# TensorE's projection, delta products and skip sums dealt out over the steps of a scan tile

## The chip, the cores and the metric

One core of a Trainium2 chip runs the whole program. The metric is device time in microseconds, the median of several runs; lower is better. In the text PE is TensorE, DVE is VectorE, ACT is ScalarE, POOL is GpSimd and SP is SyncE, which issues the DMAs.

## The reference

The model is one block of a hybrid network on x (8 images of 64 x 64 tokens, 96 channels). First a selective scan in four directions over each image, with 192 channels and 16 states per channel, then linear attention and a feed-forward layer. The part that the change touches is the scan:

```python
x_dbl = jnp.einsum('bkdl,kcd->bkcl', xs, x_proj_w)            # projection: 6 dt rows, 16 B, 16 C
dts, Bs, Cs = x_dbl[:, :, :6], x_dbl[:, :, 6:22], x_dbl[:, :, 22:]
delta = softplus(einsum('bkrl,kdr->bkdl', dts, dt_proj_w) + dt_proj_b)
def step(h, inp):                                             # over the 4096 tokens
    ul, dl, Bl, Cl = inp
    h = jnp.exp(dl[..., None] * A) * h + (dl * ul)[..., None] * Bl[:, :, None, :]
    return h, jnp.einsum('bkdn,bkn->bkd', h, Cl)
out_y = scan(step) + xs * Dk                                  # then y1 + y2 + y3 + y4 over the directions
```

Directions 1 and 3 read the image transposed (by columns), directions 2 and 3 backwards.

## The kernel before

Each image goes through a scan stage and then a stage for norm, gate, attention and feed-forward, in which the convolution of the next image is woven in. The program is written by hand for each engine, with semaphores; each engine takes its instructions in the order of the program, and that order is the whole schedule. There is no planner.

A scan stage has 16 tiles of 1024 tokens: direction k is tile.s // 4. In a tile there are 24 units. Units 0 to 15 (half 0) are the 16 states of channels 0 to 127; units 16 to 23 (half 1) hold two states each of the last 64 channels. The work of one unit goes over five engines:

- PE `spread_b` (L560) spreads the row B of a unit over 128 partitions into two of the PSUM banks 0 to 3, in bf16 (L567). It may do so when an earlier scan has read those banks (`scan_done`). Every fourth unit (u % 4 == 2) gets B by DMA and its product from POOL (`new_state`, L1357).
- DVE `mult` (L1133) multiplies it by delta times x, in place.
- ACT `decay` (L850, or L846 into PSUM for u % 4 == 2) makes exp(delta A).
- DVE `scan` (L1151) runs the recurrence over 1024 tokens into a ring of four states h. At a tile's end ACT `keep_states` (L852, L857) copies the last column of two states as the start of the same unit in the direction's next tile.
- POOL `product` (L1347) multiplies h by C, which a DMA has spread into a ring of eight.
- PE `sum_y` (L580) adds the product into y, PSUM banks 6 and 7: half 0 with an identity (L592), half 1 with a fold of 128 rows on 64 (L594). It comes 4 or 5 steps after the scan (`summed_at`). Unit 23 of a tile is summed in step 3 of the next tile, unit 0 in step 5.

y of a half starts from what is already there: `earlier_y` (L571, L577) multiplies the y of the other directions (for direction 0 the skip term, x times D) by an identity into the banks, with start=True, directly ahead of the half's first sum, after a wait until ACT has taken the half before out of the same banks (`take_y`, L859, L865; `y_taken`).

The next tile is prepared inside the current one. In PE's loop (L614) each step v is `step(v)`, that is a `spread_b` of a unit two or three ahead (after scan v; none where v % 4 == 1) and then the sums that are due, and behind it three blocks: `project` at v == 4 (four f32 matmuls over two banks, L532 and L534, two records each), `project_dt` of half 0 at v == 12 and of half 1 at v == 18 (four bf16 matmuls each, L548 and L549). All three use banks 4 and 5 (MB). What follows a block in another engine's program: ACT `take_projection` at v == 6 (L803), POOL `rests` after the product of unit 7 (L1317), ACT `middle` at v == 8 (L813), DVE `low` after scan 11 (L1100, L1103), ACT `softplus` at v == 14 and v == 19 (L818 to L825), DVE `finish_delta` half 0 before scan 18 and half 1 after scan 23 (L1106, L1115), POOL `delta_x` after products 18 and 23 (L1330). DVE's order in a group of four units from a is mult a, mult a+1, scan a, scan a+1, mult a+3, scan a+2, scan a+3 (L1155 on). SP's loop (L446) issues the loads of B and C by unit, and stores the next tile's B and C rows behind the load of unit 12.

Of the kernel before, what the change touches and what calls it, by code (L numbers as in the profile page):

```python
# [127 lines left out]
def bass_vmamba_attn_ffn(nc, x, out, w):  # L128
    with ExitStack() as ctx:
# [343 lines left out]
        def _(pe):  # L473
# [49 lines left out]
            def project(m, tile):  # L523

                if tile.s == 0:

                    pe.wait_ge(conv_act, m * PER["conv_act"] + 16)
                    pe.wait_ge(in_copied, m * PER["in_copied"] + 16)
                else:
                    pe.wait_ge(delta_ready, m * PER["delta_ready"] + tile.s * 2)  # L530
                for q in range(2):
                    pe.matmul(bank(MB + q), wx0[:, tile.k, :], tile_of(xa, slice(0, P), tile.k, tile.pos, q, 2),  # L532
                              start=True, stop=False)
                    mm = pe.matmul(bank(MB + q), wx1[:, tile.k, :],  # L534
                                   tile_of(xb, slice(0, DH), tile.k, tile.pos, q, 2), start=False, stop=True)
                mm.then_inc(proj_ready, 1)

            def project_dt(m, tile, half):


                if half == 0:
                    pe.wait_ge(stack_ready, m * PER["stack_ready"] + tile.s + 1)
                else:
                    pe.wait_ge(delta_ready, m * PER["delta_ready"] + tile.s * 2 + 1)
                rows, cols = slice(96, 96 + NDT), slice(half * P, (half + 1) * P)
                for q in range(2):
# [3 lines left out]
                mm.then_inc(dt_ready, 1)  # L550


            project(0, start)
            project_dt(0, start, 0)
            project_dt(0, start, 1)

            def image(b, more):
# [13 lines left out]
                def earlier_y(tile, half):  # L571
# [4 lines left out]
                    for q in range(2):  # L576
                        pe.matmul(ps[rows, YB + q, :], w_, tile_of(buf, rows, tile.k, tile.pos, q, 2),  # L577
                                  start=True, stop=False)

                def sum_y(tile, u):  # L580

                    half = half_of(u)
                    if u in (0, U0):
                        if tile.s * 2 + half > 0:
                            pe.wait_ge(y_taken, b * PER["y_taken"] + tile.s * 2 + half)
                        pe.sem_inc(passed, 1)
                        earlier_y(tile, half)
                    pe.wait_ge(p_done, b * PER["p_done"] + tile.s * U + u + 1)
                    for q in range(2):
                        p = cp[:, u % CR, q * T:(q + 1) * T]  # L590
                        if half == 0:
                            m = pe.matmul(bank(YB + q), ident[:, :], p, start=False, stop=(u == U0 - 1))  # L592
                        else:
                            m = pe.matmul(ps[0:DH, YB + q, :], fold[:, :], p, start=False, stop=(u == U - 1))  # L594
# [19 lines left out]
                for tile in tiles:  # L614
                    nxt = tiles[tile.s + 1] if tile.s + 1 < TILES else None
                    for v in range(U):
                        step(tile.s * U + v)
                        if nxt is not None:
                            if v == 4:
                                project(b, nxt)  # L620
                            if v == 12:
                                project_dt(b, nxt, 0)
                            if v == 18:
                                project_dt(b, nxt, 1)
                for v in range(UNITS, UNITS + 4):
                    step(v)

# [119 lines left out]
                if more:  # L747
                    project(b + 1, start)
                    project_dt(b + 1, start, 0)
                    project_dt(b + 1, start, 1)  # L750
# [9 lines left out]
        def _(act):  # L760
# [73 lines left out]
            def image(b, more):  # L834
# [46 lines left out]
                for tile in tiles:  # L881
                    nxt = tiles[tile.s + 1] if tile.s + 1 < TILES else None
                    prv = tiles[tile.s - 1] if tile.s else None
                    for v in range(U):
# [4 lines left out]
                        decays(tile.s * U + v + 2)  # L889
                        if v % 2 == 0:  # L890
                            t, u = unit(tile.s * U + v - 2)
                            if t is not None:
                                keep_states(t, u)
                        if nxt is not None:
                            if v == 6:
                                take_projection(b, nxt)
                            if v == 8:
# [3 lines left out]
                            if v == 19:  # L901
# [414 lines left out]
        def _(pool):  # L1316
# [22 lines left out]
            def image(b, more):  # L1339
# [20 lines left out]
                for tile in tiles:  # L1360
                    nxt = tiles[tile.s + 1] if tile.s + 1 < TILES else None
                    for v in range(U):
                        product(tile, v)
                        if nxt is not None:
                            if v == 7:
# [117 lines left out]
```

## Time and profile before

| | |
|---|---|
| median of 3 runs | 13719.75 us (13717.52 to 13731.08) |
| time of the profiled execution | 13707.5 us |
| span of its trace | 13705.5 us |
| busy: PE, DVE, ACT, POOL | 11116.7, 11354.5, 5608.2, 10094.0 us |
| mean granted TensorE clock | 0.866 |
| instructions | 105836 |

The first two engines and POOL are all busy for more than 70% of the span. Busy time of PE is not PE at its peak. A wait is shown as idle time of the waiting engine ahead of an instruction, with what released it. A clock of 1.0 is 2.4 GHz and 0.5 is 1.2 GHz.

### The profile page before, as it was taken

What the parts mean: (1) busy time and instruction counts of PE and PEld (TensorE: products, weight loads), DVE (VectorE), ACT (ScalarE), POOL (GpSimd) and SP (SyncE); (2) the same over time, 40 slices, a digit from 0 to 9 for tenths busy, and PEclk for the clock granted to TensorE, in tenths of its full rate; (3) what the DMA queues carried; (4) which work ended last, traced back from release to release, by engine and by line L of the source; (5) the groups of instructions that cost most, each with busy time, mean ns of one, the idle gap of its engine ahead of it and who ended that gap; (6) DMA issues with size and microseconds to landing.
All of it is one profiled execution on the core that took longest, in us unless ns stands there. A gap on an engine that the chain in (4) does not pass through costs nothing.

```text
span 13705.5 us, 105836 instructions
## 1 busy us (share of the span) xinstructions
PE 11116.7 (81%) x26416; PEld 4041.2 (29%) x26416; DVE 11354.5 (83%) x7614; ACT 5608.2 (41%) x6947; POOL 10094.0 (74%) x4420
## 2 busy tenths in 40 slices
PE   6888878888788887888878888788887888878887
PEld 2222332223322233222332223222242222422223
DVE  6888778887888878888788887888878888788886
ACT  3444444443444434444344443444434444344443
POOL 4888658885588856888468884688847888378884
PEclk8888888888888888888888888888888888888887
DMA  3556435554355533555335553455534555245552
GB/s 107 171 175 181 131 103 178 174 176 126 113 175 178 174 116 120 179 174 179 105 126 175 176 180 100 136 173 177 178 93 146 172 179 176 85 149 174 176 173 85
DMA packets 587164, 2078.46 MB, mean 152 GB/s; under 512 B 86860, under 2 KB 87404, under 8 KB 583334
## 3 DMA queue, kind: packets, MB, share of 16 engines
q1 hardware_dynamic: 586502, 2071.12, 49.8%
q8 instruction: 234, 3.83, 0.1%
q14 instruction: 428, 3.51, 0.1%
HBM read 2041.42 MB, written 29.36 MB: 151 GB/s over the span
## 4 chain that ended last, share of the span: by engine, by line
PE 45%; DVE 26%; issue 21%; ACT 3%; POOL 3%; DVEq 1%; DMA 0%; SPq 0%; POOLq 0%; ACTq 0%
DVE work L1151 17%; PE ps L592 11%; PE ps L594 7%; PE ps L567 5%; PE ps L577 5%; DVE ps L1133 4%; PE ps L534 3%; PE ps L532 3%; POOL work L1347 2%; ACT ps L846 2%; DVE ps L1093 2%; PE ps L665 1%; PE ps L664 1%; PE ps L649 1%; PE ps L548 1%
## 5 line engine op out<-in xcount | busy, mean ns | idle before, releaser
L1347 POOL TENSOR_TENSOR work<-work 128x1024 f32<-128x1024 f32 x3072 | 7301.9, 2398 | 1460.9 <-DVE work L1151 1414.8
L592 PE MATMUL ps<-work,ident 128*128 128x512 f32 x8192 | 4172.0, 643 | 0.0
L1151 DVE TENSOR_TENSOR_SCAN work<-work,carry,ps 128x1024 f32<-128x1024 f32 x1728 | 3975.0, 2328 | 2.8
L1133 DVE TENSOR_TENSOR ps<-both,ps 128x1024 f32<-128x1024 f32 x2304 | 2783.0, 1217 | 1215.8 <-PE ps L567 1207.5
L567 PE MATMUL ps<-stack,sel_b 96*128 96x512 bf16 x4608 | 1492.3, 408 | 2267.1 <-DVE work L1151 2236.5
L850 ACT ACTIVATE work<-both,a_neg 128x1024 f32<-128x1024 f32 x2304 | 2596.2, 1142 | 461.6 <-DVE work L1151 438.0
L846 ACT ACTIVATE ps<-both,a_neg 128x1024 f32<-128x1024 f32 x768 | 858.8, 1118 | 4108.3 <-DVE work L1151 4108.3
L592 PEld LDWEIGHTS ps<-work,ident 128*128 128x128 f32 x8192 | 1697.5, 208 | 1762.5 <-issue 1490.4
L594 PE MATMUL ps<-work,fold 128*64 128x512 f32 x4096 | 2207.5, 679 | 0.0
L1357 POOL TENSOR_TENSOR work<-both,work 128x1024 f32<-128x1024 f32 x768 | 1806.6, 2352 | 7.3 <-POOL both L1330 3.7
L567 PEld LDWEIGHTS ps<-stack,sel_b 96*128 96x128 bf16 x4608 | 313.1, 99 | 4085.0 <-DVE work L1151 3383.7
L1151 DVE TENSOR_TENSOR_SCAN work<-ps,carry,work 128x1024 f32<-128x1024 f32 x576 | 1353.0, 2349 | 104.3 <-ACT carry L857 83.2
L1383 POOL CAST work<-work 128x512 fp8e5<-128x512 f16 x192 | 116.9, 648 | 1713.7 <-DVE work L1284 1709.5
L1151 DVE TENSOR_TENSOR_SCAN work<-work,ps 128x1024 f32<-128x1024 f32 x576 | 1289.8, 2267 | 1.0
L594 PEld LDWEIGHTS ps<-work,fold 128*64 128x64 f32 x4096 | 556.4, 151 | 1407.1 <-issue 1216.1
L865 ACT COPY y<-ps 128x1024 f32<-128x1024 f32 (+1 forms) x256 | 375.0, 1465 | 894.3 <-PE ps L594 835.7
L823 ACT ACTIVATE dt<-ps 128x1024 f32<-128x1024 f32 x256 | 262.3, 1025 | 962.1 <-PE ps L549 962.1
L577 PE MATMUL ps<-y,ident 128*128 128x512 f32 (+1 forms) x768 | 655.2, 989 | 0.0
L1093 DVE SCALAR_TENSOR_TENSOR ps<-work,taps,ps 128x504 f32<-128x504 f32 (+2 forms) x640 | 462.7, 725 | 118.4 <-PE ps L516 55.2
L1319 POOL TENSOR_TENSOR dt<-proj,stack 108x1024 f32<-108x1024 f32 x128 | 273.2, 2134 | 324.8 <-ACT stack L811 322.9
L511 PE MATMUL ps<-padded,wconv 96*128 96x512 f32 x1024 | 496.8, 631 | 0.0
L1151 DVE TENSOR_TENSOR_SCAN work<-ps,work 128x1024 f32<-128x1024 f32 x192 | 439.5, 2289 | 37.2 <-ACT carry L857 30.9
(155 smaller groups left out, 8216.1 us busy)
## 6 DMA issues: line engine op xcount, KB each, us to landing
work<-bc SPq DMA_DIRECT2D x2560, 512.0 KB, 4.4
work<-bc SPq DMA_DIRECT2D x2560, 256.0 KB, 5.6
bc<-proj SPq DMA_DIRECT2D x128, 128.0 KB, 4.6
both<-in_x SPq DMA_DIRECT2D x8, 1536.0 KB, 9.6
work<-in_x SPq DMA_DIRECT2D x8, 1536.0 KB, 6.5
out<-y SPq DMA_DIRECT2D x8, 1536.0 KB, 5.1
y<-in_conv_w SPq DMA_DIRECT2D x1, 864.0 KB
sel_b<-in_sel_b SPq DMA_DIRECT2D x1, 576.0 KB
```

The lines of the kernel that those rows point to most:

```text
L511: mm = pe.matmul(bank(acc), wconv[:, tap, cols], xn[:, c * RT + dy:c * RT + dy + RT, dx:dx + WW], start=(tap == PE_TAPS[0]), stop=False)
L567: m = pe.matmul(bank(2 * x_pair(u) + q), sel_b[:, u, :], stack[0:96, tile.s % 2, q * T:(q + 1) * T], start=True, stop=True)
L577: pe.matmul(ps[rows, YB + q, :], w_, tile_of(buf, rows, tile.k, tile.pos, q, 2), start=True, stop=False)
L592: m = pe.matmul(bank(YB + q), ident[:, :], p, start=False, stop=(u == U0 - 1))
L594: m = pe.matmul(ps[0:DH, YB + q, :], fold[:, :], p, start=False, stop=(u == U - 1))
L846: act.activation(pair(2 * x_pair(u)), src, ACT.Exp, scale=scale).then_inc(dp_ready, 1)
L850: act.activation(da[:, v_index(u) % DR, :], src, ACT.Exp, scale=scale).then_inc(da_ready, 1)
L1093: dve.scalar_tensor_tensor(out=dst, in0=src, scalar=taps[:, t, tap:tap + 1], in1=dst, op0=ALU.mult, op1=ALU.add).then_inc(conv_tap, 1)
L1133: dve.tensor_tensor(x_, du[:, half_of(u), :], x_, ALU.mult).then_inc(mult_done, 1)
L1151: dve.tensor_tensor_scan(scan_order(h[:, u % HR, :], tile.k), scan_order(decay, tile.k), scan_order(new, tile.k), 0.0 if tile.first else c ...
L1347: pool.tensor_tensor(c_, h[:, u % HR, :], c_, ALU.mult).then_inc(p_done, 1)
L1357: pool.tensor_tensor(x_, du[:, half_of(u), :], x_, ALU.mult).then_inc(xp_ready, 1)
```

## The change

PE: `project` and `project_dt` take a list of their matmuls and can be issued in parts. The projection's first two matmuls now stand behind steps 0 and 2 and the other two behind step 4; the delta products of half 0 behind steps 12 and 13, those of half 1 behind step 20. `earlier_y` no longer starts the bank: the first unit's sum has start=True, and the two matmuls of `earlier_y` are added in between, one bank at a time: half 0 behind steps 8 and 10, half 1 behind step 22 and behind step 1 of the next tile. ACT copies the carried states ahead of the decays of the same step, takes `middle` one step later (9) and the second `softplus` three steps later (22). POOL computes `rests` after the product of unit 8.

```diff
--- before.py
+++ after.py
@@ -520,39 +520,48 @@
             group_stats(0)
             conv(0, range(16))
 
-            def project(m, tile):
-
-                if tile.s == 0:
+            def project(m, tile, pieces):
+
+                if 0 not in pieces:
+                    pass
+                elif tile.s == 0:
 
                     pe.wait_ge(conv_act, m * PER["conv_act"] + 16)
                     pe.wait_ge(in_copied, m * PER["in_copied"] + 16)
                 else:
                     pe.wait_ge(delta_ready, m * PER["delta_ready"] + tile.s * 2)
-                for q in range(2):
-                    pe.matmul(bank(MB + q), wx0[:, tile.k, :], tile_of(xa, slice(0, P), tile.k, tile.pos, q, 2),
-                              start=True, stop=False)
-                    mm = pe.matmul(bank(MB + q), wx1[:, tile.k, :],
-                                   tile_of(xb, slice(0, DH), tile.k, tile.pos, q, 2), start=False, stop=True)
-                mm.then_inc(proj_ready, 1)
-
-            def project_dt(m, tile, half):
-
-
-                if half == 0:
+                for piece in pieces:
+                    q = piece // 2
+                    if piece % 2 == 0:
+                        pe.matmul(bank(MB + q), wx0[:, tile.k, :],
+                                  tile_of(xa, slice(0, P), tile.k, tile.pos, q, 2), start=True, stop=False)
+                    else:
+                        mm = pe.matmul(bank(MB + q), wx1[:, tile.k, :],
+                                       tile_of(xb, slice(0, DH), tile.k, tile.pos, q, 2), start=False, stop=True)
+                if 3 in pieces:
+                    mm.then_inc(proj_ready, 1)
+
+            def project_dt(m, tile, half, parts):
+
+
+                if 0 not in parts:
+                    pass
+                elif half == 0:
                     pe.wait_ge(stack_ready, m * PER["stack_ready"] + tile.s + 1)
                 else:
                     pe.wait_ge(delta_ready, m * PER["delta_ready"] + tile.s * 2 + 1)
                 rows, cols = slice(96, 96 + NDT), slice(half * P, (half + 1) * P)
-                for q in range(2):
+                for q in parts:
                     src = stack[rows, tile.s % 2, q * T:(q + 1) * T]
                     pe.matmul(bank(MB + q), wdt1[rows, tile.k, cols], src, start=True, stop=False)
                     mm = pe.matmul(bank(MB + q), wdt2[rows, tile.k, cols], src, start=False, stop=True)
-                mm.then_inc(dt_ready, 1)
-
-
-            project(0, start)
-            project_dt(0, start, 0)
-            project_dt(0, start, 1)
+                if 1 in parts:
+                    mm.then_inc(dt_ready, 1)
+
+
+            project(0, start, range(4))
+            project_dt(0, start, 0, range(2))
+            project_dt(0, start, 1, range(2))
 
             def image(b, more):
 
@@ -568,14 +577,13 @@
                                       stack[0:96, tile.s % 2, q * T:(q + 1) * T], start=True, stop=True)
                     m.then_inc(b_ready, 1)
 
-                def earlier_y(tile, half):
+                def earlier_y(tile, half, q):
 
                     rows = slice(0, DH) if half else slice(0, P)
                     buf, w_ = ((xb if half else xa, dskip[rows, half, rows]) if tile.k == 0
                                else (y1 if half else y0, ident[rows, rows]))
-                    for q in range(2):
-                        pe.matmul(ps[rows, YB + q, :], w_, tile_of(buf, rows, tile.k, tile.pos, q, 2),
-                                  start=True, stop=False)
+                    pe.matmul(ps[rows, YB + q, :], w_, tile_of(buf, rows, tile.k, tile.pos, q, 2),
+                              start=False, stop=False)
 
                 def sum_y(tile, u):
 
@@ -583,15 +591,13 @@
                     if u in (0, U0):
                         if tile.s * 2 + half > 0:
                             pe.wait_ge(y_taken, b * PER["y_taken"] + tile.s * 2 + half)
-                        pe.sem_inc(passed, 1)
-                        earlier_y(tile, half)
                     pe.wait_ge(p_done, b * PER["p_done"] + tile.s * U + u + 1)
                     for q in range(2):
                         p = cp[:, u % CR, q * T:(q + 1) * T]
                         if half == 0:
-                            m = pe.matmul(bank(YB + q), ident[:, :], p, start=False, stop=(u == U0 - 1))
+                            m = pe.matmul(bank(YB + q), ident[:, :], p, start=(u == 0), stop=(u == U0 - 1))
                         else:
-                            m = pe.matmul(ps[0:DH, YB + q, :], fold[:, :], p, start=False, stop=(u == U - 1))
+                            m = pe.matmul(ps[0:DH, YB + q, :], fold[:, :], p, start=(u == U0), stop=(u == U - 1))
                     m.then_inc(y_summed, 1)
 
                 def step(v):
@@ -613,17 +619,28 @@
                 spread_b(start, 1, None)
                 for tile in tiles:
                     nxt = tiles[tile.s + 1] if tile.s + 1 < TILES else None
+                    prv = tiles[tile.s - 1] if tile.s else None
                     for v in range(U):
                         step(tile.s * U + v)
+                        if prv is not None and v == 1:
+                            earlier_y(prv, 1, 1)
                         if nxt is not None:
+                            if v in (0, 2):
+                                project(b, nxt, (v // 2,))
                             if v == 4:
-                                project(b, nxt)
-                            if v == 12:
-                                project_dt(b, nxt, 0)
-                            if v == 18:
-                                project_dt(b, nxt, 1)
+                                project(b, nxt, (2, 3))
+                            if v in (12, 13):
+                                project_dt(b, nxt, 0, (v - 12,))
+                            if v == 20:
+                                project_dt(b, nxt, 1, range(2))
+                        if v in (8, 10):
+                            earlier_y(tile, 0, (v - 8) // 2)
+                        if v == 22:
+                            earlier_y(tile, 1, 0)
                 for v in range(UNITS, UNITS + 4):
                     step(v)
+                    if v == UNITS + 1:
+                        earlier_y(tiles[-1], 1, 1)
 
 
                 pe.wait_ge(y_taken, b * PER["y_taken"] + 2 * TILES)
@@ -745,9 +762,9 @@
                                           start=(m_ == 0), stop=(m_ == HM - 1))
                     m.then_inc(f2_ready, 1)
                 if more:
-                    project(b + 1, start)
-                    project_dt(b + 1, start, 0)
-                    project_dt(b + 1, start, 1)
+                    project(b + 1, start, range(4))
+                    project_dt(b + 1, start, 0, range(2))
+                    project_dt(b + 1, start, 1, range(2))
 
                     pe.wait_ge(f_rounded, b * PER["f_rounded"] + 8)
 
@@ -886,19 +903,19 @@
                             take_y(prv, 1)
                         if v == 20:
                             take_y(tile, 0)
-                        decays(tile.s * U + v + 2)
                         if v % 2 == 0:
                             t, u = unit(tile.s * U + v - 2)
                             if t is not None:
                                 keep_states(t, u)
+                        decays(tile.s * U + v + 2)
                         if nxt is not None:
                             if v == 6:
                                 take_projection(b, nxt)
-                            if v == 8:
+                            if v == 9:
                                 middle(b, nxt)
                             if v == 14:
                                 softplus(b, nxt, 0)
-                            if v == 19:
+                            if v == 22:
                                 softplus(b, nxt, 1)
                 take_y(tiles[-1], 1)
 
@@ -1362,7 +1379,7 @@
                     for v in range(U):
                         product(tile, v)
                         if nxt is not None:
-                            if v == 7:
+                            if v == 8:
                                 rests(b, nxt)
                             if v == 18:
                                 delta_x(b, nxt, 0)
```

## Rows read from the trace of the kernel before

**Rows 1.** The page's groups of instructions (part 5): VectorE's scans and products

```profile
L1151 DVE TENSOR_TENSOR_SCAN work<-work,carry,ps 128x1024 f32<-128x1024 f32 x1728 | 3975.0, 2328 | 2.8
L1133 DVE TENSOR_TENSOR ps<-both,ps 128x1024 f32<-128x1024 f32 x2304 | 2783.0, 1217 | 1215.8 <-PE ps L567 1207.5
```

**Rows 2.** Waits, longest in total: who waited for whom, us, times, longest

```profile
DVE work L1151 <- ACT carry L857: 114.1, 471, 0.3
```

**Rows 3.** One scan stage: us, busy (x) of PE, PEld, DVE, ACT, POOL; clock

```profile
1885.00:3301.00 1416.00, 1138.25 (x2449) 373.16 (x2450) 1252.00 (x716) 593.96 (x678) 1236.51 (x524) 0.88 0.59 176
```

**Rows 4.** Timeline, TensorE, first 31 us of tile 5, image 1

```profile
2327.99 0.61 PE L567 MATMUL ps<-stack,sel_b 96*128 96x512 bf16 x2 [1.71 <-DVE work L1151]
2328.52 5.36 PE L594 MATMUL ps<-work,fold 128*64 128x512 f32 x12
2333.93 0.60 PE L567 MATMUL ps<-stack,sel_b 96*128 96x512 bf16 x2
...
2336.33 0.61 PE L567 MATMUL ps<-stack,sel_b 96*128 96x512 bf16 x2
...
2341.11 1.88 PE L532 MATMUL ps<-xa,wx 128*128 128x512 f32 x2
...
2348.93 3.79 PE L577 MATMUL ps<-y,ident 128*128 128x512 f32 x4
2352.54 1.90 PE L592 MATMUL ps<-work,ident 128*128 128x512 f32 x4
2354.27 0.60 PE L567 MATMUL ps<-stack,sel_b 96*128 96x512 bf16 x2
2354.71 1.88 PE L592 MATMUL ps<-work,ident 128*128 128x512 f32 x4
```

**Rows 5.** Timeline, VectorE, the same 31 us

```profile
2336.03 2.33 DVE L1133 TENSOR_TENSOR ps<-both,ps 128x1024 f32<-128x1024 f32 x2
...
2354.90 1.23 DVE L1133 TENSOR_TENSOR ps<-both,ps 128x1024 f32<-128x1024 f32 x1 [6.11 <-PE ps L567]
2357.06 1.23 DVE L1133 TENSOR_TENSOR ps<-both,ps 128x1024 f32<-128x1024 f32 x1 [0.92 <-PE ps L567]
```

**Rows 6.** Timeline, VectorE: product of unit 8 in first and last tile that have it

```profile
204.33 1.23 DVE L1133 TENSOR_TENSOR ps<-both,ps 128x1024 f32<-128x1024 f32 x1 [6.74 <-PE ps L567]
...
13366.33 1.23 DVE L1133 TENSOR_TENSOR ps<-both,ps 128x1024 f32<-128x1024 f32 x1 [6.07 <-PE ps L567]
```

**Rows 7.** Timeline, TensorE, tile 1 of image 1: operands read contiguously

```profile
1988.23 1.02 PE L532 MATMUL ps<-xa,wx 128*128 128x512 f32 x2
...
1992.35 1.98 PE L577 MATMUL ps<-xa,dskip 128*128 128x512 f32 x4
```

**Rows 8.** Timeline, TensorE, tile 5 of image 1, steps 18 and 19

```profile
2395.10 1.88 PE L592 MATMUL ps<-work,ident 128*128 128x512 f32 x4
2396.91 0.38 PE L548 MATMUL ps<-stack,padded 26*128 26x512 bf16 x1
...
2397.88 0.60 PE L567 MATMUL ps<-stack,sel_b 96*128 96x512 bf16 x2
```

**Rows 9.** Timeline, VectorE, the same tile, steps 20 and 24

```profile
2398.52 1.23 DVE L1133 TENSOR_TENSOR ps<-both,ps 128x1024 f32<-128x1024 f32 x1 [0.56 <-PE ps L567]
...
2410.10 1.20 DVE L1115 SCALAR_TENSOR_TENSOR both<-dt,ps 128x1024 f32<-128x1024 f32 x1
```

**Rows 10.** Timeline, TensorE, tile 3 of image 1: twelve sums at the lower clock

```profile
2144.08 7.06 PE L594 MATMUL ps<-work,fold 128*64 128x512 f32 x12
```

**Rows 11.** Busy us by stretch, and granted clock: those twelve, and twelve of tile 5

```profile
2144.00:2151.00 7.00, 7.00 (x13) 1.94 (x12) 6.76 (x4) 3.32 (x4) 6.76 (x4) 0.76 0.36 118
...
2328.00:2334.00 6.00, 5.95 (x15) 1.73 (x16) 5.76 (x4) 3.42 (x5) 5.74 (x4) 1.00 0.57 170
```

**Rows 12.** Timeline, ScalarE, tile 5 of image 1, steps 22 and 23

```profile
2404.27 1.12 ACT L846 ACTIVATE ps<-both,a_neg 128x1024 f32<-128x1024 f32 x1 [1.18 <-DVE work L1151]
...
2406.54 1.15 ACT L850 ACTIVATE work<-both,a_neg 128x1024 f32<-128x1024 f32 x1
```

## The prediction

> **What bounds the kernel now.** I read the page's groups first. DVE is the busiest engine, and two of its lines carry a tile: 24 scans of about 2.33 us and 18 products of 1.22 us [rows 1]. It never idles for long ahead of a scan, but it waits 1215.8 us ahead of the products, nearly all of it for PE's `spread_b`, L567 [rows 1]. The list of waits adds 114.1 us ahead of scans, 471 times, for ACT's copy of a carried state [rows 2]. One scan stage has 1252 us of DVE in 1416, and 1237 of POOL [rows 3]. So DVE sets the pace, POOL has little more room than DVE, and PE (1138) is late only because its queue is in order.
>
> Then the timeline, PE against DVE, in tile 5. PE starts the spread of unit 8 at 2354.27 and DVE's product starts 0.63 us later, after 6.11 us of idle time [rows 4, 5]. Ahead of that spread PE never stops: the projection from 2341.11, `earlier_y` from 2348.93, the sum of unit 0 from 2352.54 [rows 4]. The second product then idles 0.92 us: the sum of unit 1 stands between two spreads, and spread, sum and result take longer than one product [rows 4, 5]. Adding up the idle time ahead of each product by its place in the tile, over the 128 tiles, I get (us): unit 8, 556 (120 tiles, first and last in [rows 6]); unit 9, 111; unit 21, 227; units 16 and 17, 206; unit 5, 52; unit 1, 46. What remains lies in smaller places.
>
> **Prices.** A projection matmul (two records) costs 7.82/4 = 1.96 us where the next tile's direction is transposed, from 2341.11 to 2348.93 [rows 4], and (1992.35 - 1988.23)/4 = 1.03 us where it is contiguous [rows 7]. `earlier_y` for one bank costs 3.61/2 = 1.80 us strided [rows 4] and 1.98/2, about 0.95 us, contiguous [rows 7]. A unit's sum takes about 1.72, as from 2352.54 to 2354.27 [rows 4]; a spread 0.44 to the next instruction and 0.63 to the product. A loose matmul can't be cheaper than in a row, and at the lower clock a contiguous one may cost up to twice as much; I take the price in a row. The Trainium skill's page "TensorE: Matmul & The Clock Gate" (section Back-to-back issue gap) gives some 216 ns for 512 columns at full clock. The two bf16 records of a spread agree with it; by it a projection matmul of two records would be 0.43 us, and the new delay below some 130 us instead of 490. The rows of f32 and strided operands say otherwise, so the sum goes by them.
>
> **Removed: the lump ahead of unit 8.** At step 4 two projection matmuls are left, then the sum of unit 0. From scan 4's end: spread 0.5, 2 x 1.96, sum 1.72, result 0.63, about 6.8 us; the product is due after scan 5, product 7, scans 6 and 7, some 8.0 us. So it is on time, and so is unit 9 by a small margin. Both waits go, 667 us. `earlier_y` of half 0 at steps 8 and 10 hides: at step 10 DVE has `low` in the group, which gives 1.25 us. I leave 30 us for what is late there.
>
> **Added: a lump in the first group.** This speaks against the change. After scan 0 PE already has the spread of unit 3 and then 12 records of sums in a row (units 19, 20, 21), and reaches the spread of unit 4 at 2333.93, just as scan 2 ends; after the sum of unit 22 it starts the spread of unit 5 at 2336.33, which is only 0.2 us early for the product that starts at 2337.15 (the second of the pair at 2336.03) [rows 4, 5]. The change puts one projection matmul behind step 0, one bank of the previous tile's `earlier_y` behind step 1 and another projection matmul behind step 2. None has idle time to lie in before unit 5, so it is late by p + y + p - 0.2. Per tile: 2.8 us in tiles 1, 2, 9, 10; 4.6 in 3, 4, 11, 12 (projection strided); 5.5 in 5, 6, 13, 14 (both strided); 3.7 in 7 and 8; 1.6 in 15, none in 0. That is 60.8 us an image, 486 in all. Bounds: nothing if the late records overlap fully, 486 + 204 if each tile also has a low clock there.
>
> **Moved: delta products of half 1.** At step 18 they take 0.97 us between the sum of unit 14 and the spread of unit 21, to 2397.88, and that product idles 0.56 at full clock [rows 8, 9], 1.9 on average. Without them full clock gives no wait; with the lower clock 1.3 us remains. I take 80 us of the 227. At step 20 they lie behind the spread of unit 23, which is enough in time. ACT's second softplus now ends some 4.7 us after scan 21 (a decay, a decay of the next tile, exp and log of about 1.05 each, from 2404.27 and 2406.54 on [rows 12]) against 5.9 us for DVE to get to `finish_delta` at 2410.10 [rows 9]: hidden, margin 1.2 us; without it each us late is paid in each tile. Dealing half 0 over steps 12 and 13 changes nothing, since both parts stand ahead of the spread of unit 16: units 16 and 17 keep 42 us at full clock, and I take 130, as less idle time ahead of step 12 should lower the clock less often. `earlier_y` at step 22 delays the spread of unit 1 of the next tile by 0.3 us where it is strided; with some low clock I take 80 against 46.
>
> **The clock.** In tile 3 the same twelve records take 7.06 us instead of 5.36, at a granted 0.76 instead of 1.00, after 1.71 us of idle time [rows 4, 10, 11]. One such low stretch costs 1.7 us. It hits the first group in about 6 of 15 tiles, so I add 82.
>
> **Moved on ACT and POOL.** The carried state is copied ahead of the decay; the wait for the decay itself stays, so 471 times 0.1 of 0.24 us goes: 48 us off. `rests` one product later and `middle` one step later still end 1.5 us ahead of `low`. The wait of `take_projection` ends earlier, SP's store behind unit 12 waits for nothing new, and the loads of C for units 5 to 7 that follow the late sums are issued some 5 us later but needed 9 us after that: nothing. No instruction is added; the first sum only carries a start flag.
>
> **Sum.** Waits for PE: 486 + 30 + 80 + 130 + 80 + 82 = 888 against 1207.5, so 320 off; with ACT's 48, 368. The profiled span of 13705.5 becomes about 13338, its run 13340. The median is 12 us above the profiled run, so 13352; I say 13355.
>
> **The rivals.**
> - **The clock stays up.** PE's work is more even, its lower clock almost goes. Then the waits are 486 + 42 + 25 = 553, and the time is 13720 - 654 - 48, about 13020. For it: the low stretches follow idle stretches [rows 10]. Against: the steps with only a spread and a sum stay, and the new hole at steps 18 to 22 is larger. The Trainium skill says the same of the clock (the page above, What's actually happening): it is low by default, and activity raises it. Chance 0.14.
> - **Slower: low clock where PE is now late.** Taking `earlier_y` out of step 21 leaves PE more idle at steps 20 to 22, and the low stretches that follow fall on steps 23 to 1, where each us reaches DVE. Two more of 1.7 us in 120 tiles are 408 us: waits 1296, time about 13760. It decides from 3.3 us a tile above my sum. For it: [rows 10] is just that place. Against: PE works without a stop from step 22 on. Chance 0.12.
> - **The second softplus is late.** A margin of 1.2 us is lost to take_y or a low clock, and DVE waits 0.7 us more in 120 tiles: 13440. For it: three steps later in a full queue. Chance 0.13.
> - **The lump isn't the cause.** The sum of unit 0 waits for `y_taken`, and unit 8 stays as late as now, with the new delay on top: 13355 + 637, about 13990. Against: PE has no idle time there [rows 4]. Chance 0.04.
>
> **Numbers.** Forecast 13355, chance 0.57. The range 13130 to 13640 takes in half of the gain by the clock and, upward, the softplus and one low stretch more in each tile; about 0.08 lies below and 0.12 above. A measurement of this kernel can tell 0.2%, 27 us, from no change. Faster 0.81, within 0.2% 0.05, slower 0.14.
>
> **What would show it.** Right: idle ahead of unit 8's product gone, idle ahead of units 4 and 5 of 2.5 to 5.5 us a tile, more in transposed directions; the wait for L857 gone, about 0.14 us ahead of each fourth scan left; unit 21 at most 1.3. The forecast is wrong if L1133's wait for L567 stays above 1100 us or falls below 600, or if L1115 waits for L825.

## The result, and the profile after

The changed kernel takes 14585.1 us against 13718.6, a ratio of 1.0627 (95% interval 1.0609 to 1.0646). I had forecast 13355, that is a gain of 2.7%. It is 6.3% slower.

The page of the changed kernel, its groups of instructions: DVE's scans and products, as in [rows 1], and a third line, which no term of the forecast prices.

```profile
L1168 DVE TENSOR_TENSOR_SCAN work<-work,carry,ps 128x1024 f32<-128x1024 f32 x1728 | 3975.7, 2329 | 2.8
L1150 DVE TENSOR_TENSOR ps<-both,ps 128x1024 f32<-128x1024 f32 x2304 | 2790.5, 1219 | 1425.8 <-PE ps L576 1419.5
...
L1120 DVE TENSOR_TENSOR stack<-dt,stack 38x1024 bf16<-38x1024 f32 x128 | 828.9, 6476 | 110.7 <-ACT stack L833 106.9
```

Scans and products take what they took [rows 1]. The products wait 1425.8 us instead of 1215.8, where I had forecast some 890. And L1120, which is `low`, has a mean of 6476 ns. Before, the same 128 instructions had a median of 1257 ns and took 163.4 us in all (L1103). So 666 of the 875 us by which the span grew are in one instruction a tile that runs five times as long, and 210 in waits. A longer instruction is no idle time, so no list of waits shows it; DVE's busy time does, 12033.7 us instead of 11354.5.

One scan stage of the changed kernel (columns as in group 3), to be read beside [rows 3]: 1530 us instead of 1416, with more busy DVE and less busy POOL.

```profile
1984.00:3514.00 1530.00, 1180.20 (x2448) 380.13 (x2447) 1334.60 (x716) 592.80 (x679) 1220.11 (x524) 0.86 0.54 163
```

Timeline of the changed kernel around `low` in tile 5 of image 1: first DVE, then POOL.

```profile
2508.04 2.32 DVE L1168 TENSOR_TENSOR_SCAN work<-work,carry,ps 128x1024 f32<-128x1024 f32 x1
2510.39 6.63 DVE L1120 TENSOR_TENSOR stack<-dt,stack 38x1024 bf16<-38x1024 f32 x1
2517.06 2.36 DVE L1150 TENSOR_TENSOR ps<-both,ps 128x1024 f32<-128x1024 f32 x2
```

```profile
2504.55 2.14 POOL L1336 TENSOR_TENSOR dt<-proj,stack 108x1024 f32<-108x1024 f32 x1
2506.65 7.00 POOL L1364 TENSOR_TENSOR work<-work 128x1024 f32<-128x1024 f32 x3
2513.60 2.35 POOL L1374 TENSOR_TENSOR work<-both,work 128x1024 f32<-128x1024 f32 x1
```

POOL works without a hole from 2504.55 to 2515.95: `rests` (L1336), three products (L1364), a new state (L1374). `low` ends 1.07 us after that, a little less than the 1.25 us that it takes before. The kernel before, the same tile, DVE and then POOL (L1347 is `product`, L1357 a new state):

```profile
2368.76 1.25 DVE L1103 TENSOR_TENSOR stack<-dt,stack 38x1024 bf16<-38x1024 f32 x1
```

```profile
2366.56 5.66 POOL L1347 TENSOR_TENSOR work<-work 128x1024 f32<-128x1024 f32 x2 [1.28 <-DVE work L1151]
2372.18 2.34 POOL L1357 TENSOR_TENSOR work<-both,work 128x1024 f32<-128x1024 f32 x1
```

There POOL was up to date. Its next product needed scan 11, which ended as `low` began, and `low` came in between; the two products take 5.66 us instead of 4.67, so POOL paid 1 us and DVE none.

The waits by place, added up from the timeline as for the forecast (us over all tiles; "low free" is experiment 4 below, in which `low` has one SBUF operand; the 30 us of the forecast were for the y of half 0 at steps 8 and 10, which stand ahead of the spreads of units 12 and 13):

| before product of unit | before | forecast | after | low free |
|---|---|---|---|---|
| 1 | 46 | 80 | 183 | 194 |
| 4 and 5 | 52 | 568 | 580 | 589 |
| 8 and 9 | 667 | 0 | 130 | 128 |
| 16 and 17 | 206 | 130 | 374 | 193 |
| 21 | 227 | 80 | 129 | 77 |
| 0 and 13 | 14 | 30 | 25 | 50 |
| sum | 1212 | 888 | 1421 | 1231 |

### The profile page after: what moved, and what is told of

The parts are those of the page before. It is cut to its first block, busy times and chain, and to the rows that moved or that the text cites. A ratio compares the mean times of both kernels' runs of the same rounds, so it can differ in the third digit from the quotient of the medians.

```text
span 14580.2 us, 105828 instructions
## 1 busy us (share of the span) xinstructions
PE 11430.6 (78%) x26416; PEld 4078.7 (28%) x26416; DVE 12033.7 (83%) x7614; ACT 5587.1 (38%) x6947; POOL 9974.3 (68%) x4420
## 4 chain that ended last, share of the span: by engine, by line
PE 43%; DVE 27%; issue 23%; ACT 5%; DVEq 1%; POOL 0%; SPq 0%; DMA 0%; ACTq 0%; POOLq 0%
DVE work L1168 18%; PE ps L598 12%; PE ps L600 10%; PE ps L576 6%; DVE ps L1150 3%; PE ps L585 3%; ACT ps L863 3%; PE ps L539 2%; PE ps L536 2%; DVE stack L1120 2%; DVE ps L1110 2%; PE ps L682 1%; PE ps L681 1%; ACT work L867 1%; ACT dt L840 1%
## 5 line engine op out<-in xcount | busy, mean ns | idle before, releaser
L1364 POOL TENSOR_TENSOR work<-work 128x1024 f32<-128x1024 f32 x3072 | 7180.6, 2357 | 2462.8 <-DVE work L1168 2376.4
L598 PE MATMUL ps<-work,ident 128*128 128x512 f32 x8192 | 4464.8, 679 | 0.0
L1150 DVE TENSOR_TENSOR ps<-both,ps 128x1024 f32<-128x1024 f32 x2304 | 2790.5, 1219 | 1425.8 <-PE ps L576 1419.5
L576 PE MATMUL ps<-stack,sel_b 96*128 96x512 bf16 x4608 | 1584.1, 430 | 2822.0 <-DVE work L1168 2791.0
L598 PEld LDWEIGHTS ps<-work,ident 128*128 128x128 f32 x8192 | 1790.7, 221 | 1990.1 <-issue 1765.4
L600 PE MATMUL ps<-work,fold 128*64 128x512 f32 x4096 | 2325.2, 705 | 0.0
L1374 POOL TENSOR_TENSOR work<-both,work 128x1024 f32<-128x1024 f32 x768 | 1806.2, 2352 | 7.5 <-DMA work<-bc 3.7
L1120 DVE TENSOR_TENSOR stack<-dt,stack 38x1024 bf16<-38x1024 f32 x128 | 828.9, 6476 | 110.7 <-ACT stack L833 106.9
L585 PE MATMUL ps<-y,ident 128*128 128x512 f32 (+1 forms) x768 | 625.5, 901 | 0.0
L1336 POOL TENSOR_TENSOR dt<-proj,stack 108x1024 f32<-108x1024 f32 x128 | 272.9, 2132 | 319.6 <-ACT stack L828 319.6
```

Of the source, the lines that this page charges most:

```text
L576: m = pe.matmul(bank(2 * x_pair(u) + q), sel_b[:, u, :], stack[0:96, tile.s % 2, q * T:(q + 1) * T], start=True, stop=True)
L598: m = pe.matmul(bank(YB + q), ident[:, :], p, start=(u == 0), stop=(u == U0 - 1))
L600: m = pe.matmul(ps[0:DH, YB + q, :], fold[:, :], p, start=(u == U0), stop=(u == U - 1))
L1120: dve.tensor_tensor(stack[rows, tile.s % 2, :], rest[rows, :], stack[rows, tile.s % 2, :], ALU.subtract).then_inc(stack_ready, 1)
L1150: dve.tensor_tensor(x_, du[:, half_of(u), :], x_, ALU.mult).then_inc(mult_done, 1)
L1364: pool.tensor_tensor(c_, h[:, u % HR, :], c_, ALU.mult).then_inc(p_done, 1)
```

## The experiments

Theory A: `low` waits until POOL runs out of ready work, and the place of `rests` decides whether POOL has a backlog then. Rivals: TensorE's new order, or ACT's copies, slow it.

**1. `rests` and `middle` back, the dealing kept** (5 runs).

```diff
-                            if v == 9:
+                            if v == 8:
                                 middle(b, nxt)
...
-                            if v == 8:
+                            if v == 7:
                                 rests(b, nxt)
```

> Edit: the changed kernel with POOL's rests back behind the product of unit 7 and ACT's middle back at step 8; all of PE's dealing stays. In the changed kernel DVE's low (the subtraction into stack) takes 6.48 us on average instead of 1.28, 666 us in all, and each of its long instances ends about 1.1 us after a run of POOL instructions that follow each other without a hole. Theory A (low has to wait for POOL to run out of ready work, and it is the place of rests that gives POOL a backlog at that moment): low is back at 1.25 to 1.35 us, the wait of the products of units 16 and 17 falls from 374 to about 200 us since TensorE no longer idles at the lower clock behind low, and the time is 14585 - 666 - 170 = about 13750. Rival B (low is slowed by what TensorE now does at that time, the earlier_y of step 10 or the spreads that read the same tile): low stays at 6 us or more and the time within 50 us of 14585.

Measured 14184.2 us, ratio 1.035 (1.0336 to 1.0364): 401 us less than the changed kernel, half of the fall that I expected. The line of `low` by its durations (ns, min/median/max) says why:

```profile
L1120 DVE TENSOR_TENSOR stack<-dt,stack x128: 1222/1316/7377, 161.0 to 13783.7; 38x1024 bf16<-38x1024 f32 x128
```

The median is 1.3 us again, but 48 of 128 are near 7 us. They are those that prepare tiles 2, 3 and 8 to 11 of each image; all 128 together take 434 us. POOL has a backlog there even with `rests` in its old place. The two kinds are told apart by POOL alone: ahead of the 72 short ones inside the scan stages, the POOL instruction under way had begun after 0.3 to 1.2 us of idle time, ahead of each of the 48 long ones after none. The kernel before (120 short, idle time of 0.7 to 1.3 us) and the changed kernel (120 long, none) show the same. So the cause holds, and my price for undoing it didn't. The dealing has a part of its own: before, POOL idled 414 us over all tiles ahead of product 8, while DVE waited for the spread of unit 8, and here it idles 1 us there. That this pause was what kept POOL up to date in those six tiles is argued, not tested alone. Units 16 and 17 fell from 374 to 310 us only.

**2. `rests` alone back** (one run).

> Edit: the changed kernel with POOL's rests alone back behind the product of unit 7; ACT's middle stays at step 9. Theory A: low back at about 1.3 us, time within 40 us of the run with both moved back (about 13750), since the place of POOL's work decides and not ACT's. Rival (ACT's later copies into stack are what low collides with): low stays above 5 us and the time near 14580.

14194.3 us, `low` 452 us in all, median 1.32: ACT's copies have no part in it. `low` is long in 51 tiles. The time was not the expected 13750, for the reason of experiment 1.

**3. The kernel before, with this one number changed** (4 runs).

```diff
-                            if v == 7:
+                            if v == 8:
                                 rests(b, nxt)
```

> Edit: the kernel before with one number changed: POOL's rests behind the product of unit 8 instead of 7. TensorE's order, and so its load, is that of before. Theory A: low takes 5 to 7 us in 120 tiles, which adds 480 to 690 us, plus up to 170 us of lower clock behind it: 14200 to 14580. Rival B (TensorE's work is what slows low): low stays at 1.3 us and the time within 30 us of 13719.

14373.9 us, ratio 1.0487 (1.0471 to 1.0503), `low` 813 us in all:

```profile
L1103 DVE TENSOR_TENSOR stack<-dt,stack x128: 1222/6634/7147, 159.9 to 14016.6; 38x1024 bf16<-38x1024 f32 x128
```

TensorE's order is untouched. One step's delay of one POOL instruction costs the kernel before 668 us, where the whole change costs 866; 649 of the 668 are in `low`. The waits for TensorE do not grow as I had allowed for: units 16 and 17 wait 298 us instead of 206, but all products together 1199 instead of 1207.5.

**4. The changed kernel, `low` with one SBUF operand** (5 runs). The outputs are not those of the reference: the third part of the split is left out of B and dt.

```diff
-                dve.tensor_tensor(stack[rows, tile.s % 2, :], rest[rows, :], stack[rows, tile.s % 2, :],
+                dve.tensor_tensor(stack[rows, tile.s % 2, :], rest[rows, :], pair(MB, 96 + R)[rows, :],
```

> Edit: the changed kernel, only low's second operand is read from the PSUM banks 4 and 5 (the projection, in f32) instead of from stack in SBUF, so low has one SBUF input. The third part of the split of B and dt is then not what it was, which changes values and no other work. Theory A in its sharper form (two SBUF inputs need the SBUF read interface that POOL's instructions hold): low takes about 1.2 us although POOL has the same backlog, time about 13750. Rival C (any vector instruction at that place waits for POOL, or for the write into stack): low stays above 5 us, time within 60 us of 14585.

13760.4 us, ratio 1.0037 (1.0023 to 1.005). The line of `low`, then DVE and POOL at one of them:

```profile
L1120 DVE TENSOR_TENSOR stack<-dt,ps x128: 1224/1224/1226, 160.8 to 13383.9; 38x1024 bf16<-38x1024 f32 x128
```

```profile
2366.59 1.22 DVE L1120 TENSOR_TENSOR stack<-dt,ps 38x1024 bf16<-38x1024 f32 x1
```

```profile
2362.84 7.01 POOL L1364 TENSOR_TENSOR work<-work 128x1024 f32<-128x1024 f32 x3
2369.81 2.36 POOL L1374 TENSOR_TENSOR work<-both,work 128x1024 f32<-128x1024 f32 x1
```

The same unbroken POOL work, and `low` takes 1.22 us beside it. So it is the second SBUF operand that waits for POOL. `low` is the only DVE instruction in a scan tile with two of them; scans, products and `finish_delta` each have an operand in PSUM.

This run also gives what the rest of the change is worth: nothing. The product waits for TensorE are 1230 us against 1207.5. What units 8, 9, 16, 17 and 21 gain (702 us), units 1, 4 and 5 lose (685 us), and unit 13, which did not wait before, loses 35.

**5. The kernel before with `rests` late, and a cure that keeps the outputs** (10 runs). ACT copies the rest's 38 rows into the dead banks 4 and 5, and `low` reads them there.

```diff
+                act.copy(pair(MB)[64:96 + R, :], rest[64:96 + R, :]).then_inc(mid_ready, 1)
...
-                dve.tensor_tensor(stack[rows, tile.s % 2, :], rest[rows, :], stack[rows, tile.s % 2, :],
+                dve.tensor_tensor(stack[rows, tile.s % 2, :], pair(MB)[rows, :], stack[rows, tile.s % 2, :],
```

> Edit: the kernel before with rests behind the product of unit 8, as in the run of that one number (14374 us, low 6.35 us on average), but low's first operand now comes from PSUM: ACT copies the rest, 38 partitions, into the dead banks 4 and 5 as a third part of middle (about 1 us more of ACT, an engine with room). The outputs stay those of the reference. Theory A: low has one SBUF input and takes 1.2 us in every tile behind the same POOL backlog, time 13690 to 13760. Rival C (place, not operands: the earlier run without the SBUF operand was fast for another reason): low stays above 4 us, time above 14150.

13744.5 us, ratio 1.0021 (1.0012 to 1.0031): 629 us less than experiment 3, and 0.2% above the kernel before. Experiment 4 took away the one SBUF operand and this one the other, so it is neither of the two tiles but their number.

```profile
L1104 DVE TENSOR_TENSOR stack<-ps,stack x128: 1227/1228/1229, 162.8 to 13419.3; 38x1024 bf16<-38x1024 f32 x128
```

**6 to 8: what dealt-out work is worth, with the cure, `rests` at 7 and `middle` at 8.** Experiment 6 (6 runs) has the projection whole behind step 4:

```diff
-                            if v in (0, 2):
-                                project(b, nxt, (v // 2,))
                             if v == 4:
-                                project(b, nxt, (2, 3))
+                                project(b, nxt, range(4))
```

> Edit: the changed kernel with the cure of low, rests and middle back at 7 and 8, and the projection whole behind step 4; y of the other directions and the delta products stay dealt out. Theory: the projection's two loose matmuls at steps 0 and 2 make most of the delay of units 4 and 5 (589 us with low's wait gone). Without them units 4 and 5 together wait 60 to 160 us; in the eight tiles of strided projection the four matmuls and the sum of unit 0 make unit 8 late by about 2.7 us and unit 9 by 0.9, 230 to 300 us in all. All product waits about 860, time 13300 to 13400. Rival (it is the y of the tile before, at step 1, that delays them): units 4 and 5 keep over 300 us and the time stays above 13500.

13677.2 us, ratio 0.9971 (0.9959 to 0.9984), some 300 us above what I expected and above the 13500 of the rival too. Units 4 and 5 wait 199 us (expected 60 to 160, the rival over 300), units 8 and 9 420 (230 to 300), unit 1 still 173. So the projection made most of the delay of units 4 and 5, as the theory says, and my price for taking it out was wrong.

Experiment 8 (4 runs) leaves the projection as in the change and puts both banks of half 1's y behind step 21:

```diff
-                        if prv is not None and v == 1:
-                            earlier_y(prv, 1, 1)
...
-                        if v == 22:
+                        if v == 21:
                             earlier_y(tile, 1, 0)
+                            earlier_y(tile, 1, 1)
...
-                    if v == UNITS + 1:
-                        earlier_y(tiles[-1], 1, 1)
```

> Edit: the changed kernel with the cure of low, rests and middle back at 7 and 8, and both banks of half 1's y behind step 21; the projection stays at steps 0, 2 and 4 as in the change. Theory: units 4 and 5 are late by the two projection matmuls alone, 2p - 0.2, that is 1.9 us in six tiles and 3.7 in eight, 330 to 420 us in all instead of 589, and unit 1 falls from about 165 to about 50; time 13330 to 13450. Rival (the y at step 1 makes most of it): units 4 and 5 fall below 200 us and the time below 13250.

13600.6 us, ratio 0.9917 (0.99 to 0.9933). Units 4 and 5 wait 350 us and unit 1 54, both as expected: of the new lump in the first group, the projection makes about 60% and the y of the tile before 40%. The time is 150 us too high all the same; the stages between the scans, shown for experiment 7 below, are the place.

Experiment 7 (4 runs) is experiment 8 with one projection matmul behind step 3 and three behind step 4:

```diff
-                            if v in (0, 2):
-                                project(b, nxt, (v // 2,))
+                            if v == 3:
+                                project(b, nxt, (0,))
                             if v == 4:
-                                project(b, nxt, (2, 3))
+                                project(b, nxt, (1, 2, 3))
```

> Edit: as the one with the projection whole, but one projection matmul behind step 3 and three behind step 4, and both banks of half 1's y of the other directions behind step 21, where TensorE waits for scan 22 anyway, so that the first group of four is free of added work. Theory: units 1, 4 and 5 wait about 100 us together, units 8 and 9 150 to 200 (strided tiles only), units 16, 17 and 21 about 300 as in the other runs; time 13040 to 13150. Rival (the low clock of TensorE moves with the idle time and takes back half): 13200 to 13400.

13548.4 us, ratio 0.987 (0.9853 to 0.9886), above my range and above the rival's 13400. Units 1, 4 and 5 wait 146 us (expected 100), units 8 and 9 279 (150 to 200), units 16, 17 and 21 279 (300). The product waits for TensorE are 749 us, 459 less than before, but the profiled span is only 124 us shorter. The rest is behind the scan stages: from the last scan of an image to the first of the next, 281 us became 326, and the stage behind the last scan went from 202 to 251. TensorE at the start of that stage, in experiment 7:

```profile
4901.26 13.65 PE L600 MATMUL ps<-work,fold 128*64 128x512 f32 x28
4916.86 1.17 PE L646 MATMUL ps<-y,ones_d 128*128 128x512 f32 x2 [1.95 <-ACT y L880]
4917.96 2.07 PE L647 MATMUL ps<-y,ones_d 64*128 64x512 f32 x2
4919.96 2.07 PE L646 MATMUL ps<-y,ones_d 128*128 128x512 f32 x2
```

And in the kernel before, at the same point:

```profile
4993.79 15.91 PE L594 MATMUL ps<-work,fold 128*64 128x512 f32 x32
5011.65 1.13 PE L632 MATMUL ps<-y,ones_d 128*128 128x512 f32 x2 [1.95 <-ACT y L865]
5012.71 1.12 PE L633 MATMUL ps<-y,ones_d 64*128 64x512 f32 x2
5013.76 1.12 PE L632 MATMUL ps<-y,ones_d 128*128 128x512 f32 x2
```

The same 1.95 us of idle time, the same matmuls behind it, and 2.07 us for two records instead of 1.12. Windows of 20 us from the last scan's end on (columns as in group 3), experiment 7 and then the kernel before:

```profile
4903.00:4923.00 20.00, 18.05 (x35) 5.40 (x33) 1.64 (x3) 3.01 (x3) 2.85 (x2) 0.84 0.33 133
4923.00:4943.00 20.00, 20.00 (x21) 4.99 (x20) 6.38 (x10) 5.74 (x10) 0.00 (x0) 0.50 0.06 25
```

```profile
4998.00:5018.00 20.00, 18.05 (x41) 5.32 (x39) 2.55 (x4) 3.72 (x5) 2.24 (x1) 1.00 0.35 138
5018.00:5038.00 20.00, 20.00 (x39) 5.60 (x38) 11.85 (x18) 11.85 (x21) 0.00 (x0) 1.00 0.05 20
```

**9 to 11: the idle time filled.** Two matmuls whose result nobody reads stand where TensorE waits for the last y of the image.

```diff
+                for q in range(2):
+                    pe.matmul(bank(q), ones_d[:, :], xa[:, q * T:(q + 1) * T], start=True, stop=True)
                 pe.wait_ge(y_taken, b * PER["y_taken"] + 2 * TILES)
```

On top of experiment 7 (5 runs):

> Edit: the kernel of the run with the projection at steps 3 and 4 and half 1's y at step 21, plus two throwaway f32 matmuls (1.7 us) into banks 0 and 1 while TensorE waits for the last y of an image. In that kernel the scan stage is 57 us shorter than before, but the stage behind it 45 us longer in every image: TensorE comes out of an idle time of 1.95 us at 1.2 GHz and stays there for 99 us, though it works without a gap, where before it stayed at 2.4 for 75 us. Theory D (the idle time ahead of that stage drops the clock, and it does not come back by itself there): with the idle time filled the stages behind are 281 us again and the last one 202, so 13548 - 8 x 45 = about 13190. Rival E (the clock is low there for another reason, such as the work before it or the total load): the stages stay at 326 us and the time within 30 us of 13548.

13172.8 us, ratio 0.9602 (0.9589 to 0.9615). Added work of about 2 us an image takes off 376 us; the stages between are 281 us again, the last one 207. TensorE at that point, in experiment 9:

```profile
4817.92 1.98 PE L644 MATMUL ps<-xa,ones_d 128*128 128x512 f32 x4
4819.98 1.12 PE L648 MATMUL ps<-y,ones_d 128*128 128x512 f32 x2
4821.04 1.12 PE L649 MATMUL ps<-y,ones_d 64*128 64x512 f32 x2
```

On top of experiment 8 (4 runs):

> Edit: the run with half 1's y at step 21 and the projection where the change put it, plus the same two throwaway matmuls. Theory D: 13600 - 8 x 45 = about 13240. Rival E: within 30 us of 13600.

13261.8 us, ratio 0.9676 (0.9662 to 0.9691): 339 us less, theory D again. On the kernel before (10 runs):

> Edit: the kernel before plus the same two throwaway matmuls. There the clock stays at 2.4 GHz through that stage already, so theory D says nothing changes: within 25 us of 13719, stages between the scans 281 us. If the throwaway work itself cost or gained time, it would show here.

13717.8 us, ratio 1.0007 (0.9997 to 1.0016): no change, as theory D says, since the clock was up there.

**12. The fastest version without the cure** (4 runs).

> Edit: the fastest version so far (projection at steps 3 and 4, half 1's y at step 21, two throwaway matmuls ahead of the norm stage, 13173 us) without the cure: low reads both operands from SBUF again, rests stays behind the product of unit 7 and middle at step 8, where the kernel before has them. Theory A: the shorter product waits leave POOL with a backlog at low even with rests at 7, as in a part of the tiles of the first run; low takes 5 us or more in at least half of the 120 tiles, 300 to 650 us in all, and the time is 13470 to 13900, so that the cure decides whether the dealing pays. Rival: with rests at 7 low is short in nearly all tiles, and the time stays below 13250.

13560.2 us, ratio 0.9886 (0.9869 to 0.9902), 387 us above experiment 9. `low` is long in 48 of 128 tiles and takes 435 us instead of 157; the product waits for TensorE are 811 us instead of 692. The time is in the range I gave, but fewer than half of the tiles have the long `low`, so that part of the theory missed; the waits make up for it.

## Why the prediction was wrong

The step that failed is the sentence in "Moved on ACT and POOL" by which `rests` one product later costs nothing. I asked only when its result was due, and the margin was there. `middle` ends 0.8 to 1.4 us ahead of `low`, where I had written 1.5. I didn't ask what POOL's queue then looks like when DVE reaches `low`. I had counted `low`'s 1.25 us as time that the group gives, and did not ask what its two SBUF operands mean. Experiment 3, which adds that step alone, costs 668 us. Experiment 4, which takes away what it collides with, gives back 825, with 672 of them in `low` and 189 in waits for TensorE. Between my forecast of the span, 13338 us, and the measured 14580 lie 1242 us: 666 in `low`, 532 in waits for TensorE, 35 in the carried states. The Trainium skill, page "GPSIMD Engine Reference" (section Key points), says that POOL shares its SBUF interfaces with VectorE and contends with its instructions that have two SBUF inputs. The trace agrees, 6.48 us on average with two and 1.22 with one. It was the rule that spoke against the change, and the forecast had drawn on the page of TensorE alone.

- **The lump ahead of unit 8, removed:** right for DVE, though the small margin of unit 9 did not hold. Units 8 and 9 wait 130 us instead of 667 (forecast none), 84 of them at unit 9. What the term left out is POOL, which lost the pause in which it had caught up (experiment 1).
- **The lump in the first group, added:** right in place and size, 580 us against 486 + 82. Experiment 8 leaves 350 by the projection alone, where 2p - 0.2 gave 330.
- **Unit 21:** right in kind, 129 and, with `low` free, 77 us; forecast 80.
- **Units 16 and 17:** I forecast 130 and measured 374. Some 180 us belong to `low`: TensorE idles 6.93 us behind it and comes back at 1.2 GHz (next rows, changed kernel), and with `low` free it is 193. The 60 us left are a wrong guess: with `low` free, the clock is at 1.2 GHz for a time between the products of units 13 and 17 in 78 of 120 tiles, against 73 before, so dealing did not make it rarer.

```profile
2521.85 1.03 PE L576 MATMUL ps<-stack,sel_b 96*128 96x512 bf16 x2 [6.93 <-DVE work L1168]
2522.68 3.62 PE L598 MATMUL ps<-work,ident 128*128 128x512 f32 x4
```

- **Unit 1:** 183 us, forecast 80. The y behind step 22 stands between two spreads. With it behind step 21, unit 1 waits 54 us.
- **The carried states:** wrong. I took 0.1 us of each 0.24 for the copy. In the changed kernel the wait for L874 is still named 308 times with 73.2 us, and all the waits ahead of scans are 133 us instead of 145. So 12 us came off, not 48. The new order only exchanges the copies: the one of the next pair now stands directly behind the decay that the scan waits for (decay at 2471.49, copy at 2472.55, scan at 2472.82). Nor is the copy shown to be the cause, since 111 scans wait 0.24 us behind a decay that no copy follows, one at 2505.77. What makes the 0.24 us was not tried.
- **The rival "slower"** had another mechanism, low clock at steps 22 to 1. It accounts for at most some 100 us at unit 1 and not for the result. That experiment 4 ends at its 13760 us is chance: its waits stand at units 4 and 5.
- **The gain that was left over:** with `low` out of the way the dealing still gives nothing (experiment 4), since my sum for the waits, 888, was 1230: 114 too low at unit 1, 128 at units 8 and 9, 63 at 16 and 17, the rest in smaller places. Another 47 us of that run are the last image's norm stage at the lower clock (249 us instead of 202).

## What to carry to other kernels

Before an instruction of POOL is moved, list the DVE instructions with two SBUF operands and ask whether POOL will have ready work when each starts; one operand in PSUM takes the question away. Work dealt out over an in-order queue has to go where that queue idles now: the first group had none to spare, and the same matmuls at steps 3, 4 and 21 brought, with the cure and the filled hole, 4.0%. When an instruction's own duration changes, no wait shows it, so compare the mean durations of two traces before their waits.

## What the runs showed of the hardware

- A DVE instruction with two SBUF operands did not get in at the boundaries between POOL instructions that were ready one behind the other. It ended 1.1 us after the last of them, in 6.6 to 7.5 us, and POOL didn't slow down (2.36 us a product). Where POOL had to wait for a scan first, DVE got in at once and POOL's product took 1 us longer.
- TensorE's clock can stay at 1.2 GHz under almost unbroken work. In experiment 7 it was at 1.2 GHz for 99 us from 4917.8 on, with TensorE idle for only 0.77 us of them; in the kernel before, it stayed at 2.4 GHz for 61 us behind the same 1.95 us of idle time. These 1.95 us are there in every image of every run without the fill, and the long low stretch followed in all eight images of experiments 7 and 8, in the last image alone of experiments 1, 2, 4 and 6, and in none of the kernel before. Filling the idle time kept the clock up behind it in all images. The Trainium skill's page "TensorE: Matmul & The Clock Gate" (section Part 1: The HAM clock gate) says that activity releases the clock. By the trace, f32 matmuls in an almost unbroken row did not release it here for 99 us. So the idle time is needed for the fall and doesn't suffice for it; why the kernel before escapes was not settled.
